# Audio tower with top-16 attention: ScalarE runs a step's exponentials ahead of the next step's penalty

### Which function is being tuned?

```python
logits = jnp.einsum('bmd,bpd->bmp', qd * scale, kd)
_, idx = lax.top_k(logits, TOPK)                  # TOPK = 16
k_sel, v_sel = gather(k, idx), gather(v, idx)
attn = jax.nn.softmax(jnp.einsum('bmd,bmkd->bmk', q * scale, k_sel), axis=-1)
out = jnp.einsum('bmk,bmkd->bmd', attn, v_sel)
```

### Which lines change?

In each period ScalarE issues the exponentials of step j - 3 (with their two waits) after the copy of the shift row and before the penalty of step j - 2 and slot F's copy. Before, they came behind both. No other engine's program changes.

```diff
@@ -823,6 +823,13 @@
                     nc.scalar.activation(stack[RQ:RQ + 2, (i // NT) % 2, 0, P * (i % NT):P * (i % NT + 1)],
                                          pair[i % 2][RQ:RQ + 2, 0, 3 * P:4 * P], ACT.Copy).then_inc(s_rowc, 1)
 
+                i, n = steps(b, j, 3)
+                if i is not None:
+                    act.wait_ge(s_st, n + 1)
+                    if not (isinstance(b, int) and b == 0 and i < 2):
+                        act.wait_ge(s_pv, n - 1)
+                    nc.scalar.activation(wT[:, i % 2], pair[2][:, :, 0:3 * P], ACT.Exp).then_inc(s_wT, 1)
+
                 i, n = steps(b, j, 2)
                 if i is not None:
                     s = i % 2
@@ -832,13 +839,6 @@
                     nc.scalar.activation(halves(pen[:, s, 0:N]), pair[s][:, :, 0:H2], ACT.Relu,
                                          bias=top_b[:, s, 7:8], scale=-1.0).then_inc(s_pen, 1)
                 copy_out(b, j - 1, "F", front_before(b, j, front))
-
-                i, n = steps(b, j, 3)
-                if i is not None:
-                    act.wait_ge(s_st, n + 1)
-                    if not (isinstance(b, int) and b == 0 and i < 2):
-                        act.wait_ge(s_pv, n - 1)
-                    nc.scalar.activation(wT[:, i % 2], pair[2][:, :, 0:3 * P], ACT.Exp).then_inc(s_wT, 1)
 
                 i, n = steps(b, j, 4)
                 if i is not None:
```

### What does the profiler show before the change?

The page is one execution under the profiler, slowest core; times in us unless marked ns, Lnnn a source line. Parts: engine busy times, 40 slices in busy tenths (PEclk is TensorE's granted clock), DMA queues, the critical chain, the costliest instruction groups (busy, mean ns, idle before and its releaser), DMA issues. The chain is left out here.

```text
span 1477.9 us, 38087 instructions
## 1 busy us (share of the span) xinstructions
PE 1328.1 (90%) x12162; PEld 1125.1 (76%) x12162; DVE 1202.1 (81%) x1999; ACT 1006.6 (68%) x2105; POOL 327.3 (22%) x1045
## 2 busy tenths in 40 slices
PE   6954799999999899999999899999999899999996
PEld 4643588777887788777887788777887788777775
DVE  1122788998889888998889888998889888999994
ACT  1144477777777677777777677777777777776664
POOL 1003111242114211241114211241114211241111
PEclk9977799999999999999999999999999999999998
DMA  2000000010001100010001100010001100010000
GB/s 77 30 0 33 24 12 16 18 50 27 12 18 48 31 12 15 18 50 29 10 17 49 30 14 13 18 50 28 11 18 48 31 15 13 18 50 28 17 18 11
DMA packets 36802, 37.87 MB, mean 26 GB/s; under 512 B 5048, under 2 KB 36472, under 8 KB 36600
## 3 DMA queue, kind: packets, MB, share of 16 engines
q1 hardware_dynamic: 36600, 35.31, 7.7%
HBM read 22.80 MB, written 12.49 MB: 24 GB/s over the span
## 5 line engine op out<-in xcount | busy, mean ns | idle before, releaser
L554 PE MATMUL pair<-v_aug,wT 128*128 (+1 forms) x4608 | 589.7, 278 | 0.9 <-ACT o_raw L848 0.4
L554 PEld LDWEIGHTS pair<-v_aug,wT 128*128 128x128 f32 x4608 | 553.5, 193 | 19.5 <-ACT qf L809 1.5
L554 PE MATMUL pair<-stack 98*128 98x128 bf16 (+1 forms) x3072 | 478.5, 246 | 97.0 <-ACT wT L841 50.9
L554 PEld LDWEIGHTS pair<-stack 98*128 98x128 bf16 (+1 forms) x3072 | 285.6, 98 | 220.4 <-issue 151.0
L962 DVE MAX8 top_a<-pair 128x8 f32<-128x746 f32 x384 | 356.6, 929 | 67.6 <-PE pair L554 54.0
L980 DVE MAX8 top_b<-rest 128x8 f32<-128x746 f32 x384 | 358.9, 935 | 25.3 <-issue 1.6
L973 DVE MATCH_REPLACE8 rest<-top_a,pair 128x746 f32<-128x746 f32 x384 | 355.3, 925 | 0.3 <-issue 0.3
L832 ACT ACTIVATE pen<-pair,top_b 128x746 bf16<-128x746 f32 x384 | 338.9, 883 | 19.8 <-DVE top_b L980 9.9
L841 ACT ACTIVATE wT<-pair 128x768 f32<-128x768 f32 x384 | 309.7, 807 | 1.0 <-PE pair L554 1.0
L554 PE MATMUL pair<-neg_big,pen 128*128 128x128 bf16 x2304 | 309.6, 220 | 0.0
L823 ACT ACTIVATE stack<-pair 2x128 bf16<-2x128 f32 x384 | 103.3, 269 | 286.4 <-PE pair L554 267.9
(11 more groups left out here) (110 smaller groups left out, 1045.9 us busy)
## 6 DMA issues: line engine op xcount, KB each, us to landing
qk_parts<-parts SPq DMA_DIRECT2D x48, 192.0 KB, 1.9
stack<-qk_parts SPq DMA_DIRECT2D x128, 72.0 KB
stack<-qk_parts SPq DMA_DIRECT2D x128, 48.0 KB
stack<-qk_parts SPq DMA_DIRECT2D x128, 24.0 KB
x_sb<-in_x_dram SPq DMA_DIRECT2D x8, 375.0 KB
out_dram<-res SPq DMA_DIRECT2D x8, 320.0 KB
out_dram<-res SPq DMA_DIRECT2D x8, 53.0 KB
W_rows<-in_L_tok_W_dram SPq DMA_DIRECT2D x1, 320.0 KB, 3.0
```

The costliest lines, as they stand in the source:

```text
L554: return nc.tensor.matmul(o, lhsT=l, rhs=r, start=start, stop=stop, skip_group_check=True)
```

### How long did it take before?

| | |
|---|---|
| median of three runs | 1479.88 us |
| span of the profiled execution | 1477.9 us |
| TensorE (PE) busy | 1328.1 us (90%) |
| VectorE (DVE) busy | 1202.1 us (81%) |
| ScalarE (ACT) busy | 1006.6 us (68%) |
| one penalty (L832), mean of 384 | 883 ns |
| one exponentials (L841), mean of 384 | 807 ns |
| exponentials to exponentials, stretch with no front jobs | 2.97 us |
| the same, one after a period with transposes of `prob` | 3.35 us |
| the same, where S or A products fill TensorE | 3.6 to 3.9 us |
| slot F's copy of `probT` between penalty and exponentials: from its start to the next one's | 0.37 us |

### What did the forecast say?

Where no front job runs, a loop between TensorE and ScalarE was taken to set the pace. Lengthened periods at +35 us and copies leaving the loop at -6 us gave +29 us: 1509 us, range 1494 to 1526.

### What happened to the run time?

The edit cost 1.9% of the run time.

The changed kernel takes 1510.46 us (median of four runs, 1507.36 to 1511.81) against 1481.18 us for the kernel before (also four runs): a ratio of 1.019, 95% interval 1.0173 to 1.0206, so 29.3 us more. The span of the profiled execution is 1508.5 us.

The account below looks back on a forecast made before the run.

Parts of the forecast that it names:

- the new loop: TensorE-ScalarE loop from shift row to shift row, where no front job runs: 3.20 to 3.25 us, 0.25 us longer.
- some 140 periods: Periods without front job that the TensorE-ScalarE loop sets: each 0.25 us longer, +35 us.
- 177 waits: TensorE's waits for the exponentials in the kernel before, 0.29 us each; some 140 taken as periods that pay.
- some 60 periods in which a copy leaves the loop: Slot F's copy stood between penalty and exponentials: 3.35 us periods fall to about 3.25, -6 us in all.
- the periods that S or A products of the dense attention fill: Periods of 3.7 to 3.8 us, set by TensorE's own work: they stay as they are.
- plain periods: Periods set by the TensorE-ScalarE loop alone, without front job: some 140, from 2.97 us to 0.25 us longer.
- The way to the other side: Value products hide the scores' wait; plain periods near 2.97 us, copies return 0.37 us each: about 1458 us (faster: 0.09).

### Why was the prediction right?

**The main cause.** The change put TensorE's scores into the loop that sets the pace. The loop runs between TensorE and ScalarE: a small matmul of TensorE (the shift row), its copy, penalty and exponentials on ScalarE, then TensorE's masked scores and its next shift row. The masked scores need both the penalty and the exponentials, so swapping these two gains nothing by itself: 0.70 + 0.88 us to the end of the pair against 0.78 + 0.80 us. But the penalty also frees the bank for the next scores, and TensorE issues those ahead of the masked scores. With the penalty first, the scores ran beside the exponentials; with the penalty last, they start when it ends, and the masked scores stand behind them. The period of this loop went from 2.97 to 3.22 us, and of 383 periods the 155 in which it alone had set the pace paid 39.3 us together. The other periods gave 7.4 us of it back in the trace; the two profiled executions differ by 30.6 us, and the medians by 29.3 us.

**What shows it.** With one score matmul more, the changed kernel's period grew by 0.16 us to 3.38 us (1564.35 us in all), while the kernel before kept 2.97 us with the same matmul (1506.51 us): the scores are in the loop after and were not before. With TensorE's scores moved behind the shift row and ScalarE left in the changed order, the period was 2.97 us again in the last batch, where no front job runs, so ScalarE's own chain had not grown; but the kernel took 1492.44 us, since in other periods the shift row then waited for VectorE, 27.2 us in all. With the exponentials moved ahead of slot F's copy alone (it carries the result of a front job, a piece of the next batch's dense attention or projections, out of `pair[3]`) and kept behind the penalty, the kernel took 1477.23 us against 1481.87 us. Passing the penalty as well, which is the whole change, took 33.2 us more (1510.46 us).

**The sizes.** The prediction had the new loop at 3.20 to 3.25 us; it measured 3.22 us. It took some 140 periods at 0.25 us each for +35 us, out of 177 waits and without a count of periods; 155 such periods gave +39.3 us. It took some 60 periods in which a copy leaves the loop at -0.1 us each, for -6 us; 69 periods of 3.20 to 3.45 us fell, by 7.8 us together. It said that the periods that S or A products of the dense attention fill would stay; all 77 in the trace did, within 0.02 us. The sum, 1509 us, was measured as 1510.46 us.

**What it lacked.** It had no term for the copy of the dense attention's scores coming later in ScalarE's order. In one period of each of seven batches VectorE waits for that copy and ScalarE for VectorE's row maximum: 3.58 us became 4.28 us, +4.9 us in all. The small count of plain periods and this omission together came to about +9 us, and falls in other periods and at the ends of the program offset most of it. The closeness of the sum is in part luck; the size of the loop is not.

**The way to the other side.** The prediction's strongest alternative had the scores' wait hidden behind the value products, and the leaving copies giving back 0.37 us each. Neither held. The value products end well before the penalty in these periods, for TensorE waits 0.58 us for it. And with the copies' move alone, the gain was 4.6 us, since the copies feed VectorE: the penalty waited 24.4 us for VectorE there, against 9.9 us before, and 30 of the 155 loop periods grew.

The Trainium skill, Perfetto Trace Analysis, section Matmuls, advises that independent matmul groups rotate through different PSUM banks so that the evacuation of one overlaps the next group's matmuls. The trace of the kernel before agrees: the next scores ran (from 828.65 us, for 0.49 us) while the exponentials emptied the bank of the masked scores (from 828.49 us, for 0.80 us). In the changed kernel the banks rotate as before, but the bank that the next scores need is emptied last, and TensorE stood idle 126.3 us for the penalty, against 19.1 us before.

### What carries over to other kernels?

When two operations are both awaited by one consumer, their order is free only for that consumer: look for what else each of them releases, and put first the one whose release starts work that stands ahead of the consumer in another engine's order. Write the loop down across engines, link by link from starts in the trace, and count the periods in which it sets the pace; busy shares (TensorE at 90% before) would not have told this. A copy that leaves the loop is not free either, where the engine that reads it then comes late for the loop.

### What did the runs show that was not expected?

Idle time listed ahead of an instruction is not a measure of a loop's slack. In the kernel before with one score matmul more, the loop still went through the exponentials at 2.97 us, but TensorE's idle time laid to them fell from 50.9 us (177 times) to 4.2 us (13 times). The wait was still there: one row of the timeline holds the three score matmuls and the first masked-score matmul, and it lasts 1.00 us, where the same four last 0.71 us in the changed kernel with the same extra matmul. The 0.29 us between lie inside the row and are not listed as idle. The distance between starts told the truth in both.
